# Products of zeros ahead of the prefix, constants packed with the first tile, another order in the first two steps, a narrower last unit

### What is the reference?

```python
xn = layernorm(x)                              # x: 2 x 8192 x 1024
Q, K, V = xn@Wq+bq, xn@Wk+bk, xn@Wv+bv         # 16 heads of 64
R = (Q K^T / 8 * 0.99**(i-j), j <= i) V        # retention with decay
s = (norm(R)*gamma + beta) * sigmoid(xn@Wg+bg) @ Wo + bo
g = silu(gelu(xn@w1+b1) @ w2 + b2)             # 1024 -> 4096 -> 1024
out = x + s * g
```

### What was edited?

Four parts. (1) VectorE clears a 128 x 512 bf16 tile, and TensorE multiplies it by itself 28 times before prefix tile 0 (the bank is overwritten by that tile's first product) and adds ten such products of zeros between tiles 0 and 1. (2) The constants lie in front of the prefix in one tensor and come with tile 0 in one transfer; the first x chunks are requested after four prefix tiles instead of two. (3) Ahead of the loop, the key transposes of chunk 0 move up and use another bank, and the x transposes of chunk 1 stand between the two halves of Q; in the step of chunk 1, x and key transposes stand ahead of the second half of Q. (4) The last half tile is finished as two units of 256 columns, and all units use another order of the passes: the product with s is formed beside the tanh.

```diff
+UN = [(n, c, 512) for n in range(NC) for c in (0, 512)][:-1] + [(NC - 1, 512, 256), (NC - 1, 768, 256)]
+UG = [0, 8, 16, 24, 33]
...
     def sp_prog(e):
-        for j in range(NSL):
+        e.dma_start(out=CHB[:, 0:2 * NCC + 2048].bitcast(F32), in_=cxp[:, 0:NCC + 1024]
+                    ).then_inc(l_xt1[0], 16)
+        for j in range(1, NSL):
             e.dma_start(out=xpb[j // 2][:, 1024 * (j % 2):1024 * (j % 2) + 1024],
                         in_=xpre[:, 1024 * j:1024 * j + 1024]).then_inc(l_xt1[j], 16)
-            if j == 0:
-                e.dma_start(out=cS[:, :], in_=cst[:, :]).then_inc(l_cst, 16)
...
-        e.wait_ge(a_xh, 2)
+        e.wait_ge(a_xh, 4)
...
     def dve_prog(v):
...
+        v.memset(zz[:, :], 0.0).then_inc(d_zz, 1)
         v.memset(warm[:, :], 1.0).then_inc(d_wm, 1)
...
-            v.tensor_tensor(z, bank[4 + q % 4], b2S[:, c0:c0 + 512], ALU.add).then_inc(d_z, 1)
+            v.tensor_tensor(z, bank[4 + q % 4][:, 0:w], b2S[:, c0:c0 + w], ALU.add).then_inc(d_z, 1)
+            v.wait_ge(d_z, q + 1)
+            v.wait_ge(l_s[q % 2], 16 * (q // 2 + 1))
+            v.scalar_tensor_tensor(sq, z, 0.5, sq, ALU.mult, ALU.mult).then_inc(d_w, 1)
+            v.wait_ge(d_w, q + 1)
             v.wait_ge(a_th, q + 1)
-            v.scalar_tensor_tensor(th, th, 1.0, z, ALU.add, ALU.mult).then_inc(d_u, 1)
+            v.scalar_tensor_tensor(th, th, 1.0, sq, ALU.add, ALU.mult).then_inc(d_u, 1)
             v.wait_ge(d_u, q + 1)
-            v.wait_ge(l_s[q % 2], 16 * (q // 2 + 1))
-            v.scalar_tensor_tensor(th, th, 0.5, sF[q % 2], ALU.mult, ALU.mult).then_inc(d_w, 1)
-            v.wait_ge(d_w, q + 1)
             v.wait_ge(l_x[q % 2], 16 * (q // 2 + 1))
-            v.tensor_tensor(z, th, xF[q % 2], ALU.add).then_inc(d_o, 1)
+            v.tensor_tensor(z, th, xF[q % 2][:, 0:w], ALU.add).then_inc(d_o, 1)
...
     def pe_prog(t):
...
+        t.wait_ge(d_zz, 1)
+        for k in range(28):
+            mm(bank[0], zz[:, 0:128], zz[:, :], True, True)
         t.wait_ge(d_cb, 1)
         for j in range(NPT):
+            if j == 1:
+                for k in range(10):
+                    mm(bank[0], zz[:, 0:128], zz[:, :], False, False)
             t.wait_ge(a_xh, j + 1)
...
                     t.wait_ge(l_wk, 16)
+                elif c == 1 and ns == 1:
+                    t.wait_ge(a_q, 1)
                 elif ns == 1:
                     t.wait_ge(a_kt, 2 * c)
...
             t.wait_ge(d_k, 2 * c + 2)
-            t.wait_ge(a_q, 2 * c + 1)
-            k = ringb[slot(c, U_KT)]
+            if c >= 1:
+                t.wait_ge(a_q, 2 * c + 1)
+            k = ringb[slot(c, U_KT if c else U_AT)]
...
+        KT(0)
         V(0, 0)
         V(0, 1)
+        Q(0, 0)
         xT(1)
-        Q(0, 0)
         Q(0, 1)
-        KT(0)
         t.wait_ge(l_wg, 16)
         for i in range(1, NC):
...
                 asT(o, slot(i, U_AT))
+            else:
+                xT(i + 1)
+                KT(i)
             Q(i, 1)
             retained(a, 3)
-            if i + 1 < NC:
+            if o >= 0 and i + 1 < NC:
                 xT(i + 1)
-            KT(i)
+            if o >= 0:
+                KT(i)
             su(a)
...
-            for q in range(8 * g, 8 * g + 8):
-                it = (q // 2) % 4
+            for q in range(UG[g], UG[g + 1]):
+                n, c0, w = UN[q]
+                it = n % 4
```

More of the change, by code:

```diff
@@ L42, in build_nc @@
     xseg = nc.dram_tensor("xseg", [128, NC * DM], F32, kind="ExternalInput")
-    xpre = nc.dram_tensor("xpre", [128, NPT * DM], F32, kind="ExternalInput")
-    cst = nc.dram_tensor("cst", [128, NCC], F32, kind="ExternalInput")
+    cxp = nc.dram_tensor("cxp", [128, NCC + NPT * DM], F32, kind="ExternalInput")
+    xpre = cxp[:, NCC:NCC + NPT * DM]
     Wq = nc.dram_tensor("Wq", [128, NDM * DM], F32, kind="ExternalInput")
@@ L77, in build_nc @@
     AB = SB("AB", [128, 16384], BF16)
-    HB = SB("HB", [128, 16384], BF16)
+    CHB = SB("CHB", [128, 2 * NCC + 16384], BF16)
+    cS = CHB[:, 0:2 * NCC].bitcast(F32)
+    HB = CHB[:, 2 * NCC:2 * NCC + 16384]
     EB = SB("EB", [128, 5120], F32)
-    cS = SB("cS", [128, NCC], F32)
     cB = SB("cB", [128, NPT], BF16)
@@ L89, in build_nc @@
     vE = SB("vE", [128, 10], F32)
-    d_wm = SEM("warm_ready")
+    d_wm, d_zz = SEM("warm_ready"), SEM("zeros_ready")
     nY = SB("nY", [128, 10], F32)
     nT = SB("nT", [128, 10], F32)
+    zz = SB("zz", [128, 512], BF16)
     warm = SB("warm", [128, 1], F32)
@@ L115, in w1_, with w2_ @@
         return W3[:, 1024 * (k - 8) + 128 * dm:1024 * (k - 8) + 128 * dm + 128]
-    def w2_(lt, c0):
+    def w2_(lt, c0, n):
         if lt < 16:
-            return WGO[:, 1024 * lt + c0:1024 * lt + c0 + 512]
-        return AB[:, 1024 * (lt - 16) + c0:1024 * (lt - 16) + c0 + 512]
+            return WGO[:, 1024 * lt + c0:1024 * lt + c0 + n]
+        return AB[:, 1024 * (lt - 16) + c0:1024 * (lt - 16) + c0 + n]
     def xnT_(dm, t0, n):
@@ L151, in build_nc @@
     boS = EB[:, 4096:5120]
-    xpb = ([HB[:, 4096:8192].bitcast(F32), HB[:, 0:4096].bitcast(F32)]
+    xpb = ([HB[:, 0:4096].bitcast(F32), HB[:, 4096:8192].bitcast(F32)]
            + [AB[:, 4096 * k:4096 * k + 4096].bitcast(F32) for k in range(4)]
@@ L185, in hslot @@
                            else k + 8 if k < 7 else k + 10)) % 4
-    l_cst, l_bkv, l_bg, l_bo = SEM("consts_in"), SEM("bkv_in"), SEM("bgb_in"), SEM("bo_in")
+    l_bkv, l_bg, l_bo = SEM("bkv_in"), SEM("bgb_in"), SEM("bo_in")
     l_b2 = SEM("b2_in")
@@ L284, in again @@
         def again(q):
-            n, c0 = q // 2, 512 * (q % 2)
-            e.dma_start(out=xF[q % 2], in_=xseg[:, 1024 * n + c0:1024 * n + c0 + 512]
+            n, c0, w = UN[q]
+            e.dma_start(out=xF[q % 2][:, 0:w], in_=xseg[:, 1024 * n + c0:1024 * n + c0 + w]
                         ).then_inc(l_x[q % 2], 16)
-            e.dma_start(out=sF[q % 2], in_=s_scr[128 * n:128 * n + 128, c0:c0 + 512]
+            e.dma_start(out=sF[q % 2][:, 0:w], in_=s_scr[128 * n:128 * n + 128, c0:c0 + w]
                         ).then_inc(l_s[q % 2], 16)
@@ L292, in sp_prog @@
         again(1)
-        for q in range(2 * NC):
-            n, c0 = q // 2, 512 * (q % 2)
+        for q, (n, c0, w) in enumerate(UN):
             e.wait_ge(d_o, q + 1)
-            e.dma_start(out=out[128 * n:128 * n + 128, c0:c0 + 512], in_=zF[q % 2]
+            e.dma_start(out=out[128 * n:128 * n + 128, c0:c0 + w], in_=zF[q % 2][:, 0:w]
                         ).then_inc(l_out[q % 2], 16)
-            if q + 2 < 2 * NC:
+            if q + 2 < len(UN):
                 again(q + 2)
-        e.wait_ge(l_out[0], 16 * NC)
-        e.wait_ge(l_out[1], 16 * NC)
+        e.wait_ge(l_out[0], 16 * ((len(UN) + 1) // 2))
+        e.wait_ge(l_out[1], 16 * (len(UN) // 2))
     def pool_prog(e):
-        e.wait_ge(l_cst, 16)
+        e.wait_ge(l_xt1[0], 16)
         for j in range(NPT + 2):
@@ L424, in dve_prog @@
             if j == 0:
-                v.wait_ge(l_cst, 16)
+                v.wait_ge(l_xt1[0], 16)
                 v.tensor_copy(cB[:, :], cS[:, C_SQ:C_SQ + NPT]).then_inc(d_cb, 1)
@@ L596, in dve_prog @@
         v.wait_ge(l_b2, 16)
-        for q in range(2 * NC):
-            c0 = 512 * (q % 2)
-            z, th = zF[q % 2], thF[q % 2]
+        for q, (n, c0, w) in enumerate(UN):
+            z, th, sq = zF[q % 2][:, 0:w], thF[q % 2][:, 0:w], sF[q % 2][:, 0:w]
             v.wait_ge(p_y, q + 1)
@@ L647, in KT @@
                 a.wait_ge(p_sc, 4 * c)
-            src = ringb[slot(c, U_KT)].rearrange("p (h n) -> p h n", n=128)
+            src = ringb[slot(c, U_KT if c else U_AT)].rearrange("p (h n) -> p h n", n=128)
             a.copy(Kp4[0:64, :, 0, :], src[0:64]).then_inc(a_kt, 1)
@@ L771, in act_prog @@
                     gelu(g, lt)
-            for q in range(8 * g, 8 * g + 8):
+            for q in range(UG[g], UG[g + 1]):
+                w = UN[q][2]
                 a.wait_ge(d_z, q + 1)
@@ L775, in act_prog @@
                     a.wait_ge(d_o, q - 1)
-                a.activation(thF[q % 2], zF[q % 2], AF.Tanh, scale=0.5).then_inc(a_th, 1)
+                a.activation(thF[q % 2][:, 0:w], zF[q % 2][:, 0:w], AF.Tanh, scale=0.5
+                             ).then_inc(a_th, 1)
     def pe_prog(t):
@@ L1108, in pe_prog @@
                 for lt in range(NDH):
-                    if q % 8 == 0:
+                    if q == UG[g]:
                         t.wait_ge(a_h, 32 * g + lt + 1)
-                    i = mm(bank[4 + q % 4], HB[:, 512 * lt + 128 * it:512 * lt + 128 * it + 128],
-                           w2_(lt, 512 * (q % 2)), lt == 0, lt == NDH - 1)
+                    i = mm(bank[4 + q % 4][:, 0:w],
+                           HB[:, 512 * lt + 128 * it:512 * lt + 128 * it + 128],
+                           w2_(lt, c0, w), lt == 0, lt == NDH - 1)
                 i.then_inc(p_y, 1)
@@ L1188, in core_inputs @@
     m = dict(shared if shared is not None else shared_inputs(inputs))
```

(4 more changed lines are left out.)

### What did one profiled run look like?

How to read it: one execution, slowest core, us unless ns; L and a number is a source line. 1 busy time by engine, 2 the same in 40 slices (tenths; PEclk the granted TensorE clock), 3 DMA queues, 4 the chain that set the end, 5 groups by cost and what they waited for, 6 DMA issues and landing times.

```text
span 892.4 us, 16124 instructions; the slowest of 8 cores (888.6 to 892.4 us)
## 1 busy us (share of the span) xinstructions
PE 870.7 (98%) x5980; PEld 467.2 (52%) x5980; DVE 396.6 (44%) x739; ACT 318.8 (36%) x502; POOL 157.7 (18%) x157
## 2 busy tenths in 40 slices
PE   4999999999999999999999999999999999999997
PEld 2664566666666666666544444444444444444443
DVE  5834457777777777776610144001440014300243
ACT  4731045555544554444543211441114310133100
POOL 3651022333333333343310000000000000000000
PEclk9999999999999999999999999999999999999999
DMA  8999997555455544333589143101431013410133
GB/s 274 331 156 181 218 184 123 105 110 102 101 116 102 110 96 95 73 72 72 184 286 316 40 117 108 36 1 32 111 106 36 1 36 107 114 30 0 36 107 95
DMA packets 24988, 100.81 MB, mean 113 GB/s; under 512 B 2768, under 2 KB 2896, under 8 KB 20688
## 3 DMA queue, kind: packets, MB, share of 16 engines
q1 hardware_dynamic: 21600, 69.89, 25.3%
q0 software_dynamic: 3312, 29.89, 20.7%
HBM read 110.78 MB, written 31.46 MB: 159 GB/s over the span
## 4 chain that ended last, share of the span: by engine, by line
PE 96%; DMA 1%; DVE 1%; ACT 1%; issue 1%; POOL 0%; SPq 0%; DVEq 0%; ACTq 0%; POOLq 0%
PE ring L781 59%; PE psc L781 18%; PE pR L781 17%; DMA HB<-xpre 1%; PE ring L966 1%; PE ring L851 1%; PE ring L923 1%; ACT AB L636 0%; ACT W L697 0%; ACT AB L650 0%; ACT AB L649 0%; ACT xnT L627 0%; DVE EB L541 0%; PE pR L809 0%; DVE bnst L514 0%
## 5 line engine op out<-in xcount | busy, mean ns | idle before, releaser
L781 PE MATMUL ring<-xnT,W 128*128 128x128 bf16 (+1 forms) x1792 | 228.6, 288 | 0.0
L781 PEld LDWEIGHTS ring<-xnT,W 128*128 128x128 bf16 x1792 | 133.5, 98 | 90.9 <-issue 0.5
L689 ACT ACTIVATE HB<-ring,cS 128x512 bf16<-128x512 f32 x128 | 87.9, 687 | 128.1 <-PE ring L781 128.1
L603 DVE TENSOR_TENSOR EB<-psc,EB 128x512 f32<-128x512 f32 x16 | 11.1, 691 | 266.7 <-PE psc L781 266.7
L781 PE MATMUL ring<-W,xnT 128*128 128x512 bf16 x512 | 118.5, 379 | 1.9 <-ACT AB L650 1.1
L776 ACT ACTIVATE EB<-EB 128x512 f32<-128x512 f32 x32 | 20.1, 629 | 204.3 <-DVE EB L603 204.3
L781 PEld LDWEIGHTS ring<-W,xnT 128*128 128x128 bf16 x512 | 49.2, 98 | 58.6 <-issue 2.9
L636 ACT ACTIVATE AB<-ring,cS 128x128 bf16<-128x128 f32 x128 | 36.6, 368 | 78.4 <-PE ring L781 78.4
L781 PE MATMUL ring<-WGO,xnT 128*128 128x512 bf16 x256 | 60.5, 379 | 0.0
L351 POOL TENSOR_TENSOR AB<-AB,HB 128x1024 f32<-128x1024 f32 x16 | 37.6, 2352 | 121.5 <-ACT AB L667 121.5
L781 PE MATMUL ring<-WGO,EB 128*128 128x512 bf16 x256 | 57.9, 379 | 0.0
(11 more groups left out here) (152 smaller groups left out, 1053.7 us busy)
## 6 DMA issues: line engine op xcount, KB each, us to landing
HB<-xseg SPq DMA_DIRECT2D x16, 512.0 KB, 5.3
w2b<-w POOLq DMA_DIRECT2D x8, 1024.0 KB, 10.6
EB<-xseg SPq DMA_DIRECT2D x32, 256.0 KB, 3.7
EB<-s_scr SPq DMA_DIRECT2D x32, 256.0 KB, 4.0
out<-EB SPq DMA_DIRECT2D x32, 256.0 KB, 2.4
w1b<-w POOLq DMA_DIRECT2D x6, 1024.0 KB, 10.8
W<-w1b SPq DMA_DIRECT2D x1, 6144.0 KB, 24.1
xnT<-xpre SPq DMA_DIRECT2D x4, 1024.0 KB, 29.3
```

The lines of the kernel that those rows point to most:

```text
L603: v.tensor_tensor(z, bank[4 + q % 4], b2S[:, c0:c0 + 512], ALU.add).then_inc(d_z, 1)
L689: a.activation(HB[:, 512 * lt:512 * lt + 512], ring[hslot(k)][:, :], AF.Gelu, bias=cS[:, C_B1 + lt:C_B1 + lt + 1]).then_inc(a_h, 1)
L781: return t.matmul(o, l, r, start=start, stop=stop, skip_group_check=True)
```

### How long did it take before?

| | before |
|---|---|
| time, median of 3 runs (lowest to highest) | 893.57 us (892.94 to 894.79) |
| profiled execution, its time / its span | 894.01 us / 892.4 us |
| spans of the 8 cores | 888.6 to 892.4 us |
| TensorE busy | 870.7 us, 98% of the span |
| VectorE / ScalarE / GpSimd busy | 396.6 / 318.8 / 157.7 us |
| chain that ended last, by engine | PE 96%, DMA 1%, DVE 1%, ACT 1%, issue 1% |

### Did it help?

Run time stayed within half a per cent, down by 0.18%.

The changed kernel takes 891.79 us (median of 22 runs; the kernel before, in as many runs beside it, 893.47 us). The ratio is 0.9982, 95% interval 0.9975 to 0.9989: a gain of 1.7 us, where 4.6 us were forecast. The ratio leaves out the runs of over 1,000 us, two of the changed kernel, in which one die was granted a lower clock (0.81 to 0.83), and one of before. In the profiled executions the mean span of the eight cores went from 890.4 to 888.1 us, the slowest from 892.4 to 890.1 us.

A forecast was written before the change was run, and what follows sets the result against it. The prediction took TensorE to bound the kernel, with 96% of the chain of waits. Start, first two steps and end summed as 2.5 + 0.8 + 1.3 = 4.6 us, giving 888.9 us, range 887.2 to 891.0.

The forecast's parts named there:

- 2.5 us at the start: Prefix start: with products of zeros, tile 1 runs fast; two tiles take 3.78 us instead of 6.27 us, saving 2.5 us.
- 0.8 us in the first two steps: First two steps: moved key transposes remove 0.94 and 1.12 us, a new wait costs 1.3 us; net 0.8 us.
- 1.3 us at the end: After the last product: half-width passes save about 2 us, a scratch load probably returns 0.7 us; net 1.3 us.
- the class that it gave 0.07: Whole kernel: a time within 0.2% of the kernel before, chance 0.07.
- tile 0 to be off the path: Prefix start: tile 0 is not on the path, since tile 1 waits for its own data; no size given.
- in the gap: Between tiles 0 and 1: products of zeros there and ahead of tile 0 should make tile 1 run fast; no cost given.
- half a microsecond either way at tile 1: Prefix start: packing the constants may move the arrival of tile 1's data by half a microsecond either way.
- the two waits of 0.94 and 1.12 us: First two steps: 0.94 us before the second x transpose and 1.12 us inside the second step's keys, both removed.
- the new wait for the state update: Step 1's order: the state update slips about 1.7 us, so the scores that need it wait 1.3 us.
- the wait for the last scratch load: End: the last unit's scratch load, issued only after an earlier unit's store, probably returns 0.7 us of the saving.
- The way it could have failed outright: Gap before tile 1: clock falls again, state wait grows, 2.5 us vanish; about 894 us; slower was given 0.02.

### Why the direction was right and the size wrong

The forecast was 888.9 us (887.2 to 891.0), a gain of 2.5 us at the start, 0.8 us in the first two steps and 1.3 us at the end; measured were 891.79 us and a gain of 1.7 us. The forecast gave 0.91 to a gain of over 0.2%; the measured 0.18% falls in the class that it gave 0.07. The term that failed is the 2.5 us of the start: as made, it is worth nothing. The step that failed is to count the products of zeros between tiles 0 and 1 as free: they held tile 1 back until 15.38 us on the mean of the eight cores, where it started at 13.44 us with them taken out. With products of zeros and packed constants taken out again and the rest of the change kept, the kernel took 0.9981 of the time before (0.9972 to 0.9990), against 0.9982 for the whole change: the measured gain is that of the steps and the end. Three things stand behind the lost term; all times in them that name no core are means of the eight cores.

- **The saving was sized on one core, the worst.** The forecast took the two tiles after tile 0 from the one core that the page shows, where they needed 6.27 us before the higher clock came, against 3.78 us at that clock. On the mean of the eight cores they needed 4.49 us (tile 1 at 14.77, tile 3 at 19.26 us): on two cores tile 1 already ran at 0.97 us for its four products. The same sentence took tile 0 to be off the path, since tile 1 waits for its own data; on four cores before, tile 1 had been written 1.3 to 1.7 us before TensorE, slow in tile 0, took it up. Together about 1.7 us was to be had at tile 3: with the ten products of zeros before tile 1 taken out, it started at 17.60 us.

- **The filler in the gap was taken to be free.** The forecast placed ten products "in the gap" before tile 1 and gave them no price. They take 2.32 us, and a tile 0 at the higher clock leaves hardly a gap: with them out TensorE idled 0.58 us at most before tile 1 on any core. In the changed kernel tile 1 was written at 13.44 us and started at 15.38 us; with the ten products out it was written at 13.19 us and started at 13.44 us. Nor did the clock need them on most cores: in the three kernels without them, tile 1's four products took 0.97 us on 19 of 24 cores, 1.16 and 1.23 us on two and 1.75 to 1.81 us on three. There they might have helped: on core 2 of the changed kernel tile 0 ran at the lower level, and tile 1 behind the ten products at the higher.

- **The packing was allowed half a microsecond either way at tile 1, and its effect on the later tiles was not looked for.** Each row of a prefix tile now starts 1,184 bytes further on and at an odd pitch, and on the slowest core the last 1 MB transfers land 33.6 us after issue instead of 29.3 us; tile 23's statistics start at 49.2 instead of 46.3 us. Aligned rows brought 45.8 us back with the same packing. This costs little as long as the ten products hold TensorE back; it takes the lead when they do not: with them out, tile 3 was 1.5 us earlier and the second pass over the prefix only 0.3 us, after waits of 0.7 to 2.3 us for a late tile on seven of eight cores. That it is the start of the rows and not the distance between them was not taken apart. The Trainium skill's page "DMA: Bandwidth & Descriptors", section "How a descriptor splits into AXI transactions", says that a descriptor (one piece of a transfer) which does not start at a multiple of 256 bytes begins with a transaction of which the first bytes are fetched and not used; the trace agrees in direction (30.1 us with aligned rows, 33.6 us without), and no run here shows the transactions themselves.

With the ten products out and the rows aligned, or the constants in a transfer of their own, the ratio was 0.9971 and 0.9969, some 1.0 us of the 2.5 us (0.9 and 0.6 us when the spans of all cores and runs are averaged). What is still missing against the 1.7 us belongs in part to the slowest core of the kernel with aligned rows: there tile 0 came 3.26 us after the last product of zeros, and its four products took 1.76 us again.

The other two terms held. In the steps the two waits of 0.94 and 1.12 us went, and the new wait for the state update, forecast at 1.3 us, measured 1.50 us; net 0.69 us where 0.8 us was forecast. Here the mechanism was right and not only the number: the forecast let the state update slip by 1.7 us against the 2.06 us saved ahead of it, and counted from the first keys it ended at 38.09 us instead of 38.48 us, a slip of 1.67 us (each on the core of its page). At the end the forecast gave back 0.7 us to the wait for the last scratch load; on the profiled core the wait was 0.60 us and the end gained 1.4 us, but on most cores it was 0.17 us or nothing, and the mean gain is 1.8 us where 1.3 us was forecast. The way it could have failed outright, the clock falling again before tile 1, did occur in runs without the ten products, on one or two of the eight cores.

### What carries over to other kernels?

Filler that keeps TensorE's clock up belongs only where no real work can yet be ready, and its own time is a price in the sum; work that it speeds up must also be fed faster: look at when the data of the next tiles land before you count the saved time. Size a saving at a kernel's start on all cores and not on the profiled one, since arrivals there differ by microseconds and the time is that of the slowest core. When small data are packed in front of a large tensor, keep the large rows at the starts and the distance that they had, or at aligned ones.

### What did the runs show of the hardware?

The granted clock reads 1.00 in the stretch where four 512-column products took 1.76 us, and again where they took 0.97 us: the column does not show the lower of the two levels (1.2 and 2.4 GHz), the products' own durations do. So the forecast could not read from this column that no throttle was at work; that the slow products came after idle time is what the rows show. Before the change the first products after 9 us and more of idle time took 1.76 us on all eight cores, but tile 1's took 0.97 us on two cores and up to 1.81 us on others; on the slowest one the low level lasted into tile 2. The Trainium skill's page "TensorE: Matmul & The Clock Gate", section "Part 1: The HAM clock gate (the "warmup" mystery)", says that the slow state is the default, that activity lifts it, and that the point of change varies from run to run; the trace agrees, with 0.97 to 1.81 us for the same tile on different cores of one execution, and 1.76 and 1.47 us for it on core 6 in two kernels with the same start.

A break of 1.93 us between the zeros and tile 0 left the higher level in place on core 7 of the changed kernel, where the ten products followed tile 0; breaks of 2.42 and 3.26 us ahead of tile 0 were followed by four products of 1.76 us. The fall can also come later: behind breaks of 1.77 us ahead of tile 0 and of 2.27 us ahead of a later tile the four products took 0.97 us, and those of the next tile 1.81 us. So these runs give no length of break that is safe.

Where tile 0 lands differs by core and by execution whatever the kernel: before, its statistics started at 4.6 to 4.8 us on four cores and at 7.1 to 7.5 us on the other four. It is always one core of two neighbours (0 and 1, 2 and 3, 4 and 5, 6 and 7) that gets its tile late: in all 28 such pairs of the seven profiled executions the two differ by 0.8 to 2.8 us, and which of them is late changes from one execution to the next. In 25 of the 28 pairs the late core also has the longer span, so this arrival has a large part in which core is the slowest. Why is not shown by these traces.
